# Softplus's last sum moved from VectorE to GpSimd, and the first batch's sums from GpSimd to VectorE

### What is the reference?

```python
def attn(x, ...):                       # the state-space block
    h = x * rsqrt(mean(x * x) + EPS) * norm_scale
    xs, res = split(h @ w_in, 2)        # 512 channels each
    res = silu(res)
    xs = silu(causal_depthwise_conv(xs, conv_w, conv_b))   # 4 taps
    delta, B, C = split(xs @ w_xproj, [16, 32])
    delta = softplus(delta @ w_dt + b_dt)
    deltaA = exp(delta[..., None] * -exp(A_log))           # 16 states
    deltaBx = (delta * xs)[..., None] * B[:, :, None, :]
    ys = scan(h_t = deltaA_t * h_(t-1) + deltaBx_t)
    out = (einsum('blcn,bln->blc', ys, C) + xs * D) * res
    return x + out @ w_out
x = x + layernorm(attn(layernorm(x)))
x = x + layernorm(experts(layernorm(x)))    # cumulative sums, 8 experts, softmax router, two branches
```

### What does the change do?

For all batches but the first, softplus's last sum (d1) is made by GpSimd instead of VectorE. For the first batch alone, VectorE makes the sums of conv block 3 and all sums and products of softplus (in one run of 16 operations ahead of the first scan), ScalarE leaves out its "minus one", and silu of `xs` is made ahead of three of the four residual copies. The beats of many tasks move too, also in stages B and L; of the timetable only lines of the front are shown.

```diff
-    ("F", "tap", "act"): (None, 38, None, 41),
-    ("F", "cv", "pool"): (None, 44, None, 55),
-    ("F", "res", "pe"): (33, 40, 43, 62),
-    ("F", "res", "act"): (34, 44, 44, 68),
-    ("F", "silu", "act"): (70,),
-    ("F", "proj", "pe"): (72,),
-    ("F", "proj", "act"): (77,),
-    ("F", "w", "pool"): (102, 103, 119, 124),
-    ("F", "w2", "pool"): (102, 105, 122, 125),
-    ("F", "d1", "dve"): (96, 105, 123, 123),
-    ("F", "dx", "pool"): (108, 109, 127, 131),
...
+    ("F", "tap", "act"): (None, 37, None, 45),
+    ("F", "cv", "pool"): (None, 45, None, 64),
+    ("F", "res", "pe"): (36, 41, 45, 55),
+    ("F", "res", "act"): (43, 49, 50, 60),
+    ("F", "silu", "act"): (67,),
+    ("F", "proj", "pe"): (77,),
+    ("F", "proj", "act"): (83,),
+    ("F", "w", "pool"): (97, 106, 120, 121),
+    ("F", "w2", "pool"): (99, 111, 123, 127),
+    ("F", "d1", "pool"): (102, 112, 127, 128),
+    ("F", "dx", "pool"): (117, 118, 128, 129),
...
             def conv_task(b, c, use):
+                if b.is_first and c == 3:
+                    pool.wait_ge(first_taps, TAPS - 1)
+                    for back in range(1, TAPS):
+                        pool.sem_inc(f_pool.step(f"cv{c}{back}"), 1)
+                    return
...
             def w_task(b, c, use):
 
+                if b.is_first:
+                    return
                 e, v = scratch[:, c % 2, :], scratch[:, 2 + c % 2, :]
                 pool.wait_ge(f_act.sem, f_act.done(b, f"u{c}"))
                 pool.tensor_tensor(v, e, v, ALU.subtract).then_inc(f_pool.step(f"w{c}"), 1)
 
             def w2_task(b, c, use):
 
+                if b.is_first:
+                    return
                 v = scratch[:, 2 + c % 2, :]
                 pool.wait_ge(f_pool.sem, f_pool.done(b, f"w{c}"))
                 pool.tensor_tensor(v, v, dx[b.parity][:, c, :], ALU.add).then_inc(f_pool.step(f"w2{c}"), 1)
 
+            def d1_task(b, c, use):
+                if b.is_first:
+                    return
+                pool.wait_ge(f_act.sem, f_act.done(b, f"ln{c}"))
+                pool.wait_ge(f_pool.sem, f_pool.done(b, f"w2{c}"))
+                pool.tensor_tensor(delta[b.parity][:, c, :], delta[b.parity][:, c, :], scratch[:, 2 + c % 2, :], ALU.add).then_inc(f_pool.step(f"d1{c}"), 1)
+
             def dx_task(b, c, use):
-                pool.wait_ge(f_dve.sem, f_dve.done(b, f"d1{c}"))
+                if b.is_first:
+                    return
+                pool.wait_ge(f_pool.sem, f_pool.done(b, f"d1{c}"))
                 pool.tensor_tensor(dx[b.parity][:, c, :], delta[b.parity][:, c, :], xs[b.parity][:, c, :], ALU.mult).then_inc(f_pool.step(f"dx{c}"), 1)
...
-                if n == 0:
+                if n == 0 and q.is_first:
+                    pool.wait_ge(first_sums, 8 * half + 8)
+                elif n == 0:
                     pool.wait_ge(f_pool.sem, f_pool.done(q, f"dx{2 * half + 1}"))
...
             def proj_task(b, k, use):
-                pe.wait_ge(f_act.sem, f_act.done(b, "silux"))
+                if b.is_first:
+                    pe.wait_ge(first_silu, 1)
+                else:
+                    pe.wait_ge(f_act.sem, f_act.done(b, "silux"))
...
+                if c == 1 and b.is_first:
+                    act.wait_ge(f_dve.sem, f_dve.done(b, "cvC2"))
+                    act.wait_ge(f_pool.sem, f_pool.done(b, "cv33"))
+                    act.preload_act_table_set("silu_and_others")
+                    act.activation(xs[b.parity][:, :, :], xs[b.parity][:, :, :], ACT.Silu).then_inc(first_silu, 1)
                 act.wait_ge(f_pe.sem, f_pe.done(b, f"res{c}"))
                 act.activation(res[b.parity][:, c, :], use.bank[:, :], ACT.Copy).then_inc(f_act.step(f"res{c}"), 1)
 
             def silu_task(b, k, use):
+                if b.is_first:
+                    act.wait_ge(f_act.sem, f_act.done(b, "res3"))
+                    act.activation(res[b.parity][:, :, :], res[b.parity][:, :, :], ACT.Silu).then_inc(first_silu, 1)
+                    act.preload_act_table_set(EXP_SET)
+                    act.wait_ge(f_pe.sem, f_pe.done(b, "proj"))
+                    act.wait_ge(first_silu, 2)
+                    act.sem_inc(f_act.step("silux"), 1)
+                    act.sem_inc(f_act.step("silur"), 1)
+                    return
                 act.wait_ge(f_dve.sem, f_dve.done(b, "cvC2"))
...
             def ln_task(b, c, use):
...
                 e, v = scratch[:, c % 2, :], scratch[:, 2 + c % 2, :]
                 act.activation(delta[b.parity][:, c, :], e, ACT.Ln, bias=one[:, 0:1]).then_inc(f_act.step(f"ln{c}"), 1)
                 act.wait_ge(f_act.sem, f_act.done(b, f"v{c}"))
-                act.activation(v, v, ACT.Identity, bias=minus_one[:, 0:1]).then_inc(f_act.step(f"u{c}"), 1)
+                if b.is_first:
+                    act.wait_ge(f_act.sem, f_act.done(b, f"ln{c}"))
+                    act.sem_inc(f_act.step(f"u{c}"), 1)
+                else:
+                    act.activation(v, v, ACT.Identity, bias=minus_one[:, 0:1]).then_inc(f_act.step(f"u{c}"), 1)
...
-                if n == 0:
-                    act.wait_ge(f_dve.sem, f_dve.done(q, f"d1{c}"))
+                if n == 0 and q.is_first:
+                    act.wait_ge(first_sums, 4 * c + 3)
+                elif n == 0:
+                    act.wait_ge(f_pool.sem, f_pool.done(q, f"d1{c}"))
...
+            def sum_first_taps(b):
+                for back in range(1, TAPS):
+                    dve.wait_ge(f_act.sem, f_act.done(b, f"tp3{back}"))
+                    if back > 1:
+                        dve.wait_ge(first_taps, back - 1)
+                    dve.tensor_tensor(xs[b.parity][:, 3, back:], xs[b.parity][:, 3, back:], scratch[:, (2 + back) % 4, 0:T - back], ALU.add).then_inc(first_taps, 1)
+
+            def sum_first_steps(b):
+                for c in range(CT):
+                    e, v, step, fed = scratch[:, c % 2, :], scratch[:, 2 + c % 2, :], delta[b.parity][:, c, :], dx[b.parity][:, c, :]
+                    dve.wait_ge(f_act.sem, f_act.done(b, f"u{c}"))
+                    dve.scalar_tensor_tensor(out=v, in0=v, scalar=-1.0, in1=e, op0=ALU.add, op1=ALU.subtract).then_inc(first_sums, 1)
+                    dve.wait_ge(first_sums, 4 * c + 1)
+                    dve.tensor_tensor(v, fed, v, ALU.subtract).then_inc(first_sums, 1)
+                    dve.wait_ge(first_sums, 4 * c + 2)
+                    dve.tensor_tensor(step, step, v, ALU.add).then_inc(first_sums, 1)
+                    dve.wait_ge(first_sums, 4 * c + 3)
+                    dve.tensor_tensor(fed, step, xs[b.parity][:, c, :], ALU.mult).then_inc(first_sums, 1)
...
-            def d1_task(b, c, use):
-                dve.wait_ge(f_pool.sem, f_pool.done(b, f"w2{c}"))
-                dve.wait_ge(f_act.sem, f_act.done(b, f"ln{c}"))
-                dve.tensor_tensor(delta[b.parity][:, c, :], delta[b.parity][:, c, :], scratch[:, 2 + c % 2, :], ALU.add).then_inc(f_dve.step(f"d1{c}"), 1)
...
+                if q.turn is None and q.const == -1 and 8 * slot + beat == FIRST_TAPS:
+                    sum_first_taps(q.shift(1))
+                if q.turn is None and q.const == -1 and 8 * slot + beat == FIRST_SUMS:
+                    sum_first_steps(q.shift(1))
```

More of the change, by code:

```diff
@@ L39, in exists, with is_first @@
         return self.turn is not None or 0 <= self.const < NB
+    @property
+    def is_first(self):
+        return self.turn is None and self.const == 0
     def count(self, per_batch, more):
@@ L90 @@
 LATE = 24
+FIRST_TAPS, FIRST_SUMS = 60, 100
 TIMETABLE = {
-    ("B", "keep", "pool"): (245,),
+    ("B", "keep", "pool"): (257,),
     ("F", "sum", "act"): (0,),
[L94 to L102, removed]
-    ("F", "cvB", "dve"): (34, None, 38, None),
@@ L104 @@
-    ("F", "cvC", "dve"): (36, None, 39, None),
-    ("F", "tap", "act"): (None, 38, None, 41),
-    ("F", "cv", "pool"): (None, 44, None, 55),
-    ("F", "res", "pe"): (33, 40, 43, 62),
-    ("F", "res", "act"): (34, 44, 44, 68),
-    ("F", "silu", "act"): (70,),
-    ("F", "proj", "pe"): (72,),
-    ("F", "proj", "act"): (77,),
[L112 to L116, removed]
@@ L117 @@
-    ("F", "ex", "act"): (93, 96, 108, 117),
-    ("F", "ln", "act"): (95, 99, 110, 120),
-    ("F", "w", "pool"): (102, 103, 119, 124),
-    ("F", "w2", "pool"): (102, 105, 122, 125),
-    ("F", "d1", "dve"): (96, 105, 123, 123),
[L122 to L137, removed]
-    ("B", "xnT", "act"): (319, 320),
-    ("B", "cum", "dve"): (322, 322),
-    ("B", "rt", "pe"): (324, 325, 327, 330),
-    ("B", "rt", "act"): (328, 331, 332, 334),
@@ L142 @@
[L142 to L152, removed]
-    ("B", "wa", "pool"): (358,),
-    ("B", "gT", "pe"): (373,),
-    ("B", "gT", "act"): (374,),
-    ("L", "cum", "pe"): (346, 350, 362, 375, 387, 391, 402, 428),
@@ L157 @@
-    ("L", "xv", "pe"): (349, 359, 367, 378, 394, 423, 426, 431),
-    ("L", "cum", "act"): (356, 358, 369, 378, 390, 392, 408, 433),
[4 rows of a table removed]
```

(102 more changed lines are left out.)

### What did one profiled run look like?

The page is one execution under the profiler, slowest core; times in us unless marked ns, Lnnn a source line. Parts: engine busy times, 40 slices in busy tenths (PEclk is TensorE's granted clock), DMA queues, the critical chain, the costliest instruction groups (busy, mean ns, idle before and its releaser), DMA issues.

```text
span 2415.1 us, 35863 instructions
## 1 busy us (share of the span) xinstructions
PE 2128.0 (88%) x9268; PEld 1287.7 (53%) x9268; DVE 2173.3 (90%) x2820; ACT 1842.0 (76%) x3897; POOL 1854.3 (77%) x1324
## 2 busy tenths in 40 slices
PE   5587789898998989899898989989898998988888
PEld 2355455464655546465554645555464655545454
DVE  1899999999999999999999999999998999999921
ACT  6575787869688786978778697887869788785644
POOL 3869797887879788787878878797887879787620
PEclk8797899999999999999999999999999999999999
DMA  6011110211102020111102021110202001011100
GB/s 139 31 40 41 31 49 19 67 31 59 36 28 58 18 71 28 62 32 34 52 20 68 28 62 33 30 55 23 67 27 62 31 29 56 21 60 34 31 2 16
DMA packets 83400, 101.69 MB, mean 42 GB/s; under 512 B 23480, under 2 KB 49872, under 8 KB 83168
## 3 DMA queue, kind: packets, MB, share of 16 engines
q1 hardware_dynamic: 83168, 99.06, 13.6%
HBM read 90.13 MB, written 8.91 MB: 41 GB/s over the span
## 4 chain that ended last, share of the span: by engine, by line
DVE 34%; issue 26%; PE 19%; POOL 11%; ACT 8%; DVEq 1%; DMA 1%; POOLq 0%; ACTq 0%; SPq 0%
DVE h L1347 15%; DVE yT L1363 11%; PE bank L798 10%; POOL bx L766 5%; PE stateT L971 3%; PE bank L950 3%; DVE xs L1257 2%; ACT decay L1217 2%; POOL scratch L684 1%; POOL scratch L690 1%; DVE rows L1283 1%; DVE prod L1329 1%; POOL dx L694 1%; PE bank L936 1%; DVE cumT L1303 1%
## 5 line engine op out<-in xcount | busy, mean ns | idle before, releaser
L766 POOL TENSOR_TENSOR bx<-dx,B_rows 128x1024 f32<-128x1024 f32 x512 | 1204.8, 2366 | 224.3 <-DVE h L1347 183.8
L1347 DVE TENSOR_TENSOR_SCAN h<-decay,bx 128x512 f32<-128x512 f32 x1024 | 1238.6, 1210 | 65.6 <-ACT decay L1217 54.8
L1217 ACT ACTIVATE decay<-delta,decay_rate 128x512 f32<-128x512 f32 x1024 | 703.2, 693 | 273.5 <-DVE h L1347 270.4
L971 PE MATMUL stateT<-ident,h 128*128 128x128 f32 x4096 | 640.7, 288 | 200.7 <-DVE h L1347 107.0
L971 PEld LDWEIGHTS stateT<-ident,h 128*128 128x128 f32 x4096 | 482.6, 146 | 541.1 <-issue 269.1
L1363 DVE SCALAR_TENSOR_TENSOR yT<-stateT,C_tok,yT 128x512 f32<-128x512 f32 x960 | 696.4, 726 | 24.9 <-PE stateT L971 23.8
L798 PE MATMUL bank<-k_to_expert,cumT 128*128 128x512 f32 x512 | 261.2, 635 | 6.8 <-DVE prod L1329 6.7
L798 PE MATMUL bank<-q_to_expert,xnT 128*128 128x512 f32 x512 | 249.2, 611 | 0.0
L798 PE MATMUL bank<-hT,w_in_sb 128*128 128x512 f32 x512 | 243.2, 600 | 5.5 <-DVE rows L1283 3.6
L1183 ACT ACTIVATE cum_sb<-bank,gate 128x64 f32<-128x64 f32 x1024 | 222.7, 328 | 28.7 <-PE bank L798 26.9
L950 PE MATMUL bank<-expert_to_out,prodT 128*128 128x256 f32 x1024 | 239.2, 379 | 0.0
(11 more groups left out here) (155 smaller groups left out, 2578.4 us busy)
## 6 DMA issues: line engine op xcount, KB each, us to landing
B_rows<-B_scratch SPq DMA_DIRECT2D x256, 256.0 KB, 3.2
x_front<-in_L_attn_x SPq DMA_DIRECT2D x16, 512.0 KB, 4.9
x_back<-in_L_attn_x SPq DMA_DIRECT2D x16, 512.0 KB, 4.1
out<-x_back SPq DMA_DIRECT2D x16, 512.0 KB, 4.2
w_in_sb<-in_L_attn_w_in SPq DMA_DIRECT2D x1, 1024.0 KB, 5.9
cum_sb<-in_L_ffn_V_fwd SPq DMA_DIRECT2D x2, 256.0 KB
prod<-in_L_ffn_W_inv_exp SPq DMA_DIRECT2D x2, 256.0 KB
xnT<-in_L_ffn_W_fwd SPq DMA_DIRECT2D x2, 256.0 KB
```

Of the source, the lines that this page charges most:

```text
L766: pool.tensor_tensor(bx[use % BX_RING][:, :, :], dx[q.parity][:, 2 * half:2 * half + 2, :], row, ALU.mult).then_inc(s_bx.step(f"{n},{half} ...
L971: last = pe.transpose(stateT[j % 2][:, c * P:(c + 1) * P], h[n % 2][:, c, j * P:(j + 1) * P], ident[:, :])
L1217: act.activation(decay[c % 2][:, :], delta[q.parity][:, c, :], ACT.Exp, scale=decay_rate[:, c, n:n + 1]).then_inc(s_exp.step(f"{n},{c}"), 1)
L1347: dve.tensor_tensor_scan(h[n % 2][:, c, :], decay[c % 2][:, :], bx[(2 * n + c // 2) % BX_RING][:, c % 2, :], 0.0, ALU.mult, ALU.add).then_ ...
```

### How long did it take before?

| | |
|---|---|
| time, median of 3 runs | 2422.79 us (2420.79 to 2425.93) |
| profiled execution: its time, its span | 2417.08 us, 2415.1 us |
| VectorE (DVE) busy | 2173.3 us, 90% of the span |
| TensorE (PE) busy | 2128.0 us, 88% |
| GpSimd (POOL) busy | 1854.3 us, 77% |
| ScalarE (ACT) busy | 1842.0 us, 76% |
| chain that ended last, by engine | DVE 34%, issue 26%, PE 19%, POOL 11%, ACT 8% |

### Faster or slower?

New time over old: 0.996, so close to no change.

The changed kernel takes 2413.45 us (median of seven runs; 2411.88 to 2414.17) against 2422.79 us before (seven runs; 2419.45 to 2428.44): ratio 0.996, 95% interval 0.9942 to 0.9978. That is 9.3 us less, where 36 us less were forecast, and 2413 us lies above the forecast range of 2367 to 2410 us.

What follows compares the result with a forecast made beforehand. VectorE was taken to set the pace in all batches but the first. From 2422.8 us, 28 us (40 saved less 12 lost by scans) and 8 us for the first batch were subtracted, giving 2387 us, range 2367 to 2410 us.

Steps and rivals of the forecast that it cites:

- The four sums lie on the engine that sets the pace: Steady batches: VectorE paces, so four sums of 675 ns taken off it save 2.7 us per batch, 40 us over fifteen.
- GpSimd's four sums of 1.28 us make the scans lose 0.8 us per batch: Softplus stretch of steady batches: GpSimd's added sums, partly hidden by three bx buffers, cost scans 12 us in all.
- The moved beats: Timetable of all batches: the forecast counted no gain or loss for tasks moved to other beats.
- the stretch after the last scan: End of the kernel: the forecast said the tail gives nothing.
- The first batch's branch: First batch: table load 3.7 us earlier, first scan near 57 instead of 68.23 us; 8 of 11 us kept.
- The strongest other side: Softplus stretch: GpSimd becomes the pace, passing on 5.1 us per batch less 2.7 saved, giving 2451 us; slower: 0.07.

### Why was the prediction wrong?

The change gives 9.3 us (ratio 0.996), where 36 us were forecast. The main cause is that time taken off VectorE came back as waits for TensorE. With the last sum of softplus left out altogether, on the kernel before, the time was 2421.4 us instead of 2424.7 us (ratio 0.9988, 0.997 to 1.0006): the 40 us that were counted for it were not there. VectorE's waits for TensorE's transposes grew from 23.8 to 72.5 us in the traces, of which a part can be between executions.

**"The four sums lie on the engine that sets the pace, so they give 2.7 us per batch, 40 us in all."** This step failed. VectorE was 97% busy, and I read that as "the others follow". But TensorE was busy 125 of the same 135 us, and it makes its transposes in order behind long products. The same four products took 3.71 us at a granted clock of 0.50 (1.2 GHz) and 1.98 us at 1.00 (2.4 GHz), and a transpose behind those at 0.50 came 3.6 us late. Of the 4.8 us per batch that VectorE waited for transposes without the sum, 4.6 us ended in a half-clock stretch or in the 4 us behind one. The size of 2.7 us per batch was right only where the clock held: with TensorE kept busy by doubled transposes (the scan's transposes made twice in four of sixteen slots), batches at a granted clock of 1.00 took 140.6 to 140.7 us with the sums and 137.3 to 138.6 us without. Over the whole kernel the same four sums were worth 3 us in the kernel as it stood, 33 us with half of one of TensorE's products left out, and 42 us with the transposes doubled. In the changed kernel itself, a middle batch went from 140.6 to 139.9 us, where 1.9 us less had been forecast: VectorE was busy 2.0 us less and idle 1.3 us more, and its waits for transposes rose from 1.2 to 2.2 us. With the transposes doubled there too, time at half clock fell from 9.6 to 2.1 us per batch and the kernel took 2408.3 us (ratio 0.9926). So holding the clock gave back some 8 us of the missing 27, and the rest stayed missing with the clock mostly held.

**"GpSimd's four sums of 1.28 us make the scans lose 0.8 us per batch, 12 us."** The mechanism was right: the scan's waits for `bx` beyond the first grew from 1.3 to 23.3 us. With the sum on GpSimd for all batches and all other tasks at their old beats, the kernel took 2452.1 us, 31 us more than with the sum left out. The size was not right as a whole. In the traces, which lie 23.5 us apart, the stretch from the second to the last batch's first scan was 10.8 us longer, near the 12 us; another 13.7 us came in the start and the first batch's scan, for which nothing had been counted. The first scan's part of it, 6.1 us, does not arise in the changed kernel, where VectorE makes the first batch's sums.

**The moved beats were taken for nothing.** That step failed too, and it is the second largest term. The changed code on the old timetable took 2444.4 us (ratio 1.0093); on the new one its ratio is 0.996. So the new beats give about 32 us, which pays for GpSimd's 31 us. In the middle batches the scan's waits for `bx` fell from about 2 to 0.2 us per batch, and `yT`'s for transposes from 3.6 to 2.2 us. They also lengthened the stretch after the last scan from 121.5 to 127.4 us (122.4 us with the old beats), a stretch that the forecast had left as it was.

**"The first batch's branch (its sums on VectorE, silu of `xs` ahead of the residual copies) makes the first scan 11 us earlier and is worth 8 us."** The worth came out about right by luck, the way to it was wrong. With the old beats on both sides the branch gave 8 us (2452.1 to 2444.4 us), though the two ratios' intervals overlap. In the changed kernel the first scan came 3.2 us earlier. Silu began 1.9 us earlier, but the residual products then waited 4.05 us for a copy that stands behind silu on ScalarE, and the projection behind them started at 40.30 us instead of 38.05 us. Softplus behind it, with all its sums on VectorE, gave 5.5 us, where 7.3 us were counted. Here I had followed one chain and not asked who waits for the task that is put back.

**The strongest other side, GpSimd setting the pace (2451 us),** has nearly the time that the move alone gave, 2452.1 us, but this is in part luck: the 2451 us had counted the first batch's branch, which that kernel lacks, and its middle batches lost more by waits for transposes (2.7 us per batch more than before) than by waits for `bx` (about 1 us more). The new beats kept it from happening; in the changed kernel the scan waits 6.4 us for `bx`, less than the 10.7 us of before.

The terms by the ratios, in per cent of 2423 us: sums off VectorE -0.12, onto GpSimd +1.35, the first batch's branch -0.30, the new beats -1.33. Together this is -0.40%, about -10 us. This is one order of the steps: in other surroundings the same sums were worth 33 and 42 us. What they are worth on the new beats is open, since the changed kernel was not run with the sum left out or back on VectorE.

Why TensorE's clock falls is shown in part. Without the sum, TensorE idled 1.4 to 2.2 us in each of four slots (a slot is a sixteenth of a batch's scan) among which most slow stretches begin, and filling them with repeated transposes cut the time at half clock from 12.0 to 3.1 us per batch, and the kernel without the sum from 2421.4 to 2401.4 us. Half of one product left out, which gives TensorE more idle time, raised it from 7.5 to 12.3 us per batch and made the kernel before 17 us slower by its ratio of 1.0067. The Trainium skill, "TensorE: Matmul & The Clock Gate", section "HAM oscillation — how this bites in real kernels", says that waits inside a loop throttle TensorE again, so that the work behind each wait starts slow. These runs agree in that less idle time left less slow time, but not in that each wait does it: in the kernel without the sum, 26 slow stretches began in ten batches of at least four such slots each, and no single idle time was over 2.4 us. And in the kernel before, the same filling left 7.2 of 7.5 us and cost 18 to 20 us. There the slow stretches began in slot 13 eight times in ten batches instead of twice. So where a slow stretch falls matters too, and what sets its place is not settled. Nor is it settled which of the moved beats give the 32 us: with only the back stages put on their old beats the changed kernel took 2630.4 us.

### What carries over to other kernels?

Two engines that are both over 90% busy in a loop are coupled: before time is credited to the busier one, leave its work out for free and see whether the kernel gets faster. Read the granted clock batch by batch beside the waits; where TensorE has short idle times ahead of long products, the clock can cost more than a change on another engine saves (20 us here, against 3 us for the sum). In a kernel whose engines follow one timetable, a change of who does a task and a change of when are two changes, and the second may be as large as the first (32 us and 31 us here).

### What did the runs show of the hardware that was not expected?

- Less work for TensorE made one kernel slower, and more work made one faster: with half of one product left out, 2437.7 us (ratio 1.0067) and 12.3 instead of 7.5 us per batch at half clock; with sixteen transposes repeated in each of four slots of the kernel without the sum, 2401.4 instead of 2421.4 us and 3.1 instead of 12.0 us at half clock.
- Batches with the same 133.0 us of VectorE work took 137.7, 142.1 and 147.0 us at mean granted clocks of 1.00, 0.98 and 0.93. The mean clock alone does not fix a batch's length: with the sum and half of one product left out, batches at a mean clock of 0.96 took 139.4 to 140.6 us.
- The first batch's sum took 1.73 to 1.75 us on VectorE beside GpSimd's sums, and 0.69 us in the changed kernel, where GpSimd stood idle beside all sixteen of VectorE's operations. The Trainium skill, "GPSIMD Engine Reference", section "Specifications", names contention of GpSimd with VectorE's instructions that have two inputs in SBUF; the first batch agrees. The middle batches do not: in the kernel before, 10 of the 40 sums of ten batches lay for three quarters of their time beside a product of GpSimd's and took 676 to 682 ns, no longer than those with nothing beside them, and the 604 scans that lay wholly beside GpSimd's work took 1209 ns (median), against 1211 ns for the 111 with none beside them. No run here was made to tell why.
